# One loop over 128 local attention groups, local rows stored by query tile, pooling rows loaded as f32 and added in pairs on GpSimd

### Which function is being tuned?

```python
local  = _local_attention(heads(q), heads(k), heads(v))       # q, k, v = split(x @ qkv_w + qkv_b)
pooled = x.reshape(B, 64, 256, D).mean(axis=2)                 # every core needs all of x
rk, rv = split(pooled @ rkv_w + rkv_b)
remote = latent_attention(x @ rq_w + rq_b, rk, rv) @ rout_w + rout_b
gate   = sigmoid(local @ gl_w + remote_h @ gr_w)
x = layernorm(x + (gate * local + (1 - gate) * remote_h) @ out_w + out_b)
x = layernorm(x + shared_ffn(x) + routed_ffn(x))               # 16 experts, 4 of them a row
```

### What does the change do?

Slots give way to one loop over 128 groups, G from 0 to 131: scores of G, transposes of G - 3, values of G - 4 and the projection units of the next chunk beside them, with no drained iterations at a chunk's end. `tails` moves to G = 8, 40 and 72. The first scores of a chunk wait for its keys only, its first values for all values. `local_sb` holds four query tiles, and each is stored once its 8 groups are done (16 stores of 256 KB for 4 of 1 MB), in a scratch layout by query tile. The pooling loads keep f32 (1 MB each, ring of three), are issued by SyncE and take two neighbouring tiles of 128 rows; GpSimd adds the two into bf16 `pair_sum`, and TensorE does two matmuls a pair instead of four. The first 4 pairs still come ahead of the groups; then 18 per 32 groups, and the last 6 at every second group up to G = 108.

```diff
-        for c in range(4):                                   # GpSimd, before
...
-            for j in range(0 if c == 0 else 16 * c - 8 + RN, 64 if c == 3 else 16 * c + 8 + RN):
-                if j >= RN:
-                    e.wait_ge(pool_mm, j - RN + 1)
-                e.dma_start(out=ring[:, j % RN], in_=R3(d["x_all"])[:, j:j + 65:64, :]
-                            ).then_inc(s_ring[j % RN], 16)
+        def add_pair(j):                                     # GpSimd
+            e.wait_ge(s_ring[j % RN], 16 * (j // RN + 1))
+            if j >= 2:
+                e.wait_ge(pool_mm, j - 1)
+            e.tensor_tensor(out=pair_sum[:, j % 2, :], in0=ring[:, j % RN, 0, :], in1=ring[:, j % RN, 1, :],
+                            op=OP.add).then_inc(pair_ok, 1)
...
+        for j in range(64):
+            if j == 6:
+                e.wait_ge(s_xfm[0], 64)
+                own_rows(3)
...
+            add_pair(j)

+        def store(Q):                                        # SyncE
+            e.wait_ge(pv_ev, 8 * (Q + 1))
+            e.dma_start(out=d["local_sp"][:, Q], in_=local_sb[:, Q % 4]).then_inc(k.s_locsp[Q % 4], 16)
+        def pair(j):
+            if j >= RN:
+                e.wait_ge(pair_ok, j - RN + 1)
+            e.dma_start(out=ring[:, j % RN], in_=R3(d["x_all"])[:, 2 * j:2 * j + 2, :]
+                        ).then_inc(s_ring[j % RN], 16)
         turn(1)
-        turn(2)
-        store(0)
-        turn(3)
-        for c in range(1, 4):
-            store(c)
+        e.wait_ge(s_rqw, 16)
+        for j in range(64):
+            if j == 5:
+                turn(2)
+            if j == 28:
+                turn(3)
+            for Q in range(12):
+                if j == 13 + 9 * Q // 2:
+                    store(Q)
+            pair(j)
+        for Q in range(12, 16):
+            store(Q)

         def pool_pair(j):                                    # TensorE
-            e.wait_ge(s_ring[j % RN], 16 * (j // RN + 1))
-            m0 = (j // 2) % 32
-            for h in range(2):
-                for b in range(2):
...
+            e.wait_ge(pair_ok, j + 1)
+            h, m0 = divmod(j, 32)
+            for b in range(2):
+                o = 64 * h + 32 * b
+                m = e.matmul(ps_pool[o:o + 32, :], zpool[:, 32 - m0:64 - m0],
+                             pair_sum[:, j % 2, b * 512:(b + 1) * 512], start=(m0 == 0), stop=(m0 == 31))

+        for G in range(NG + 4):                              # TensorE; ScalarE and VectorE alike
+            if G < NG:
+                scores(*divmod(G, 32))
+            if 3 <= G < NG + 3:
+                turns(*divmod(G - 3, 32))
+            if G >= 4:
+                values(*divmod(G - 4, 32))
+            for c, j, kind in units_beside(G):
+                unit(c, j, kind)
+            for j in pairs_beside(G):
+                pool_pair(j)
+            if G == 112:
+                latents()
```

More of the change, by code:

```diff
@@ L36 @@
           ("corr_in", [128, 16]), ("rc_in", [128, 496]), ("lo_in", [128, 256])]
-SCRATCH = [("local_sp", [128, 8, 2048], BF16), ("y1_sp", [16, 128, 1024], F32),
+SCRATCH = [("local_sp", [128, 16, 8, 128], BF16), ("y1_sp", [16, 128, 1024], F32),
            ("hs_sp", [16, 128, 16, 128], BF16),
@@ L46 @@
 CONSTS_LATE = [("vbrep", [128, 1024]), ("rvb", [128, 256])]
-CONSTS_GE0 = [("zpool", [128, 64]), ("maskA0B", [128, 512]), ("sides", [128, 256]), ("pickA", [128, 128])]
+CONSTS_GE0 = [("zpool", [128, 64]), ("maskA0B", [128, 512]), ("sides", [128, 256])]
 class Kern:
@@ L90, in declare @@
     k.s_outw, k.s_routerw = k.sem("outw_ld"), k.sem("routerw_ld")
-    k.s_locsp = k.sem("locsp")
+    k.s_locsp = [k.sem(f"locsp{i}") for i in range(4)]
     k.s_gu = [k.sem(f"gu_ld{i}") for i in range(4)]
@@ L100 @@
 CST_ALL = 16 * (len(CONSTS_SP) + len(CONSTS_SP0))
-GEC_ALL = 16 * (len(CONSTS_GE) + len(CONSTS_GE0))
+GEC_ALL = 16 * (len(CONSTS_GE) + len(CONSTS_GE0) + 1)
 Y1ST_ALL = 16 * 8
@@ L112 @@
 NL = len(LATER)
-RN = 4
+RN = 3
 NCG = 6
@@ L156, in phase0 @@
     xfmh = v_sb[1][:, 2, :].rearrange("p (n m) -> p n m", n=8)
-    local_sb = S("local_sb", [128, 8, 512], BF16)
-    ring = S("ring", [128, RN, 2, 1024], BF16)
+    local_sb = S("local_sb", [128, 4, 8, 128], BF16)
+    ring = S("ring", [128, RN, 2, 1024], F32)
+    pair_sum = S("pair_sum", [128, 2, 1024], BF16)
+    pickA = v_sb[1][:, 0, 0:128]
     p_b = S("p_b", [128, 2, 256], BF16)
@@ L164, in phase0 @@
     rvv = S("rvv", [128, 4, 2], F32)
-    pooledlm = S("pooledlm", [128, 512], BF16)
+    pooledlm = q_sb[0][:, 0, :]
     ps_pool = PS("ps_pool", [128, 512], F32)
@@ L182, in phase0 @@
     tail_cp = k.sem("tail_cp")
-    pool_mm, plm = k.sem("pool_mm"), k.sem("plm")
+    pool_mm, plm, pair_ok = k.sem("pool_mm"), k.sem("plm"), k.sem("pair_ok")
     sc_mm, mx, ex, nm = (k.sem(n) for n in ("sc_mm", "mx", "ex", "nm"))
@@ L188, in phase0, with units_beside, pairs_beside @@
     dve_to = lambda n: max(v for _, v in PR[:n + 1])
-    ITER = 32 + 4
-    def units_of(slot, i):
-        if slot > 3:
+    keys_to = lambda c: pr_base(c) + (25 if c == 0 else 15)
+    NG = 128
+    def units_beside(G):
+        c, i = divmod(G, 32)
+        if c > 2:
             return []
-        kinds = proj_units(slot)
+        kinds = proj_units(c + 1)
         n = len(kinds)
-        if slot == 0:
-            return list(enumerate(kinds)) if i == 0 else []
         lo, hi = n * i // 32, n * (i + 1) // 32
-        return [(j, kinds[j]) for j in range(lo, hi)] if i < 32 else []
+        return [(c + 1, j, kinds[j]) for j in range(lo, hi)]
+    def pairs_beside(G):
+        done = lambda n: 4 + (18 * n // 32 if n < 96 else 54 + min(6, (n - 96) // 2))
+        return range(done(G), done(G + 1))
     def gpsimd_p0(e):
@@ L215, in gpsimd_p0, with own_rows @@
             e.dma_start(out=t[nm_][:], in_=d[nm_ + "_in"]).then_inc(k.s_gec, 16)
+        e.dma_start(out=pickA, in_=d["pickA_in"]).then_inc(k.s_gec, 16)
         e.memset(t["epsv"][:], 1e-5).then_inc(k.s_eps, 1)
-        for c in range(4):
[L218 to L225, removed]
+        def own_rows(c):
+            e.dma_start(out=xown[:], in_=R3(d["x_own"][c * 512:(c + 1) * 512, :])).then_inc(s_xown, 16)
+        def add_pair(j):
[4 more added lines that the diff above has]
+                            op=OP.add).then_inc(pair_ok, 1)
+        e.wait_ge(x0_mm, 10)
+        own_rows(1)
+        e.wait_ge(s_xfm[1], 64)
+        own_rows(2)
+        for j in range(64):
+            if j == 6:
+                e.wait_ge(s_xfm[0], 64)
+                own_rows(3)
+            if j == 31:
                 e.wait_ge(s_xfm[1], 128)
@@ L249, in turn @@
                                       ).then_inc(s_xfm[c % 2], 16)
[L251 to L254, removed]
-        turn(1)
-        turn(2)
-        store(0)
-        turn(3)
-        for c in range(1, 4):
-            store(c)
-        e.wait_ge(k.s_locsp, 64)
+        def store(Q):
[6 more added lines that the diff above has]
+                        ).then_inc(s_ring[j % RN], 16)
+        turn(1)
+        e.wait_ge(s_rqw, 16)
[10 more added lines that the diff above has]
+            store(Q)
+        for s in k.s_locsp:
+            e.wait_ge(s, 64)
     def tensor_p0(e):
@@ L273, in pool_pair @@
         def pool_pair(j):
-            e.wait_ge(s_ring[j % RN], 16 * (j // RN + 1))
-            m0 = (j // 2) % 32
-            for h in range(2):
-                for b in range(2):
-                    o = 64 * h + 32 * b
-                    m = e.matmul(ps_pool[o:o + 32, :], zpool[:, 32 - m0:64 - m0],
-                                 ring[:, j % RN, h, b * 512:(b + 1) * 512], start=(j == 0), stop=(j == 63))
+            e.wait_ge(pair_ok, j + 1)
[4 more added lines that the diff above has]
+                             pair_sum[:, j % 2, b * 512:(b + 1) * 512], start=(m0 == 0), stop=(m0 == 31))
             m.then_inc(pool_mm, 1)
@@ L341, in scores @@
             if g == 0:
-                n = pr_base(c + 1) - 1
-                e.wait_ge(pr_act, act_to(n))
-                e.wait_ge(pr_dve, dve_to(n))
+                e.wait_ge(pr_act, act_to(keys_to(c)))
                 if c >= 1:
@@ L368, in values @@
             qt, f = divmod(g, 8)
+            if g == 0:
+                e.wait_ge(pr_dve, dve_to(pr_base(c + 1) - 1))
             if G >= 1:
@@ L399, in tensor_p0 @@
         first_turns(0, 8)
[L400 to L422, removed]
+        for j, kind in enumerate(proj_units(0)):
+            unit(0, j, kind)
+        e.wait_ge(k.s_gec, GEC_ALL)
+        e.wait_ge(bd_zero, 1)
+        for j in range(4):
+            pool_pair(j)
[9 more added lines that the diff above has]
+            for j in pairs_beside(G):
+                pool_pair(j)
+            if G == 112:
+                latents()
     def scalar_p0(e):
@@ L483, in take_values @@
             e.wait_ge(pv_mm, G + 1)
[L484 to L506, removed]
-                    m.then_inc(pr_act, 1)
[L508 to L516, removed]
```

(84 more changed lines are left out.)

### Where does the old version spend its time?

One profiled execution on the slowest core, in us unless ns is written; L12 is line 12 of the kernel. 1 busy time (PEld: TensorE's weight loads), 2 busy tenths in 40 slices (PEclk: granted clock), 3 DMA queues, 4 the chain that ended last, 5 costly groups with the idle time before them and its releaser, 6 DMA issues. The chain is left out here.

```text
span 1491.1 us, 23210 instructions; the slowest of 8 cores (1445.0 to 1491.1 us)
## 1 busy us (share of the span) xinstructions
PE 1136.7 (76%) x6255; PEld 515.6 (35%) x6255; DVE 744.5 (50%) x1772; ACT 557.8 (37%) x1311; POOL 270.6 (18%) x306
## 2 busy tenths in 40 slices
PE   5688789888464554876977999958999995649774
PEld 2333333333131122332333444424555553213331
DVE  4036666767572625363744565412333331228887
ACT  3326356474342141534344111124555552201222
POOL 3011011111002012010112002012222221073420
PEclk9799999999555776987999999979999998778996
DMA  9989989797708987474776999498777679899995
GB/s 149 159 112 143 116 141 137 128 127 130 107 2 184 183 174 138 105 167 114 156 169 128 167 180 188 111 249 269 231 235 234 234 217 187 268 306 312 324 327 197
DMA packets 139961, 268.50 MB, mean 180 GB/s; under 512 B 23792, under 2 KB 77808, under 8 KB 138816
## 3 DMA queue, kind: packets, MB, share of 16 engines
q0 software_dynamic: 61728, 141.26, 54.0%
q1 hardware_dynamic: 78112, 125.74, 28.5%
HBM read 275.84 MB, written 91.75 MB: 247 GB/s over the span
## 5 line engine op out<-in xcount | busy, mean ns | idle before, releaser
L1547 PE MATMUL ps<-sdw,hsr 128*128 128x512 bf16 x512 | 128.1, 411 | 42.6 <-issue 23.0
L1475 PE MATMUL ps<-wxs,xT 128*128 x632 | 155.2, 390 | 3.4 <-DMA wxs<-wb_sp 2.4
L475 ACT ACTIVATE p_b<-ps_sc,mn_sb 128x128 bf16<-128x128 f32 x256 | 91.6, 363 | 148.4 <-DVE mn_sb L558 148.1
L286 PE MATMUL ps_pr<-xfm,qkvw 128*128 128x512 bf16 x512 | 127.4, 399 | 5.1 <-DMA qkvw<-qkv_w 5.1
L1321 POOL DMA_INDIRECT xr<-y1b_sp,tok x79 | 74.8, 947 | 282.5 <-PE tr L1484 216.1
L1795 DVE TENSOR_TENSOR h<-sg,ps 128x256 bf16<-128x256 bf16 x79 | 33.3, 421 | 167.9 <-ACT sg L1571 129.0
L1475 PE MATMUL ps<-wxs,hT 128*128 x316 | 86.8, 400 | 38.0 <-DVE yb L1809 35.2
L232 POOL DMA_DIRECT2D ring<-x_all x64 | 45.0, 706 | 296.0 <-PE ps_pool L279 284.9
L1547 PEld LDWEIGHTS ps<-sdw,hsr 128*128 128x128 bf16 x512 | 52.3, 104 | 118.8 <-issue 69.3
L555 DVE COPY_PREDICATED ps_sc<-pick,ps_sc 128x256 f32<-128x256 uint32 x128 | 54.5, 426 | 72.6 <-PE ps_sc L352 72.5
L1584 ACT COPY yb<-ps 128x512 f32<-128x512 f32 x79 | 46.3, 586 | 112.9 <-DMA ys_sp<-yb 73.9
(11 more groups left out here) (227 smaller groups left out, 1899.7 us busy)
## 6 DMA issues: line engine op xcount, KB each, us to landing
ys_sp<-yb SPq DMA_DIRECT2D x79, 512.0 KB
ring<-x_all POOLq DMA_DIRECT2D x64, 512.0 KB, 10.4
wb_sp<-wx_in POOLq DMA_DIRECT2D x16, 768.0 KB, 8.0
wxs<-wx_in POOLq DMA_DIRECT2D x12, 768.0 KB, 42.5
xres<-x_own SPq DMA_DIRECT2D x16, 512.0 KB, 8.4
y_sp<-y1f SPq DMA_DIRECT2D x16, 512.0 KB, 7.0
hsr<-hs_sp SPq DMA_DIRECT2D x16, 512.0 KB
y1r<-y_sp SPq DMA_DIRECT2D x16, 512.0 KB
```

Source lines behind the costliest of these rows:

```text
L286: i = e.matmul(out, lhs(kk), rhs(kk), start=(kk == 0), stop=(kk == 7))
L475: a = e.activation(out=p_b[:, G % 2, hh * 128:(hh + 1) * 128], in_=ps_sc[G % 2][:, hh * 256 + 128:hh * 256 + 256], func=AF.Exp, bias=mn_sb ...
L1475: m = e.matmul(out, x, wxs[at // 512][:, bass.DynSlice(off, 512)], start=start, stop=stop)
L1547: m = e.matmul(psd[T % 2][nh][:], hsr[:, T % 4, c, :], sdw[:, c, nh * 512:(nh + 1) * 512], start=(c == 0), stop=(c == 15))
```

### What were the times without the change?

| | before |
|---|---|
| median of 3 runs | 1485.58 us (1478.28 to 1487.65) |
| profiled execution, its own time | 1492.6 us |
| its span, slowest core | 1491.1 us |
| granted TensorE clock of that core, mean | 0.869 |
| TensorE / VectorE / ScalarE / GpSimd busy | 76% / 50% / 37% / 18% |
| software queue: packets, MB, share of 16 engines | 61728, 141.26, 54.0% |
| hardware queue: packets, MB, share of 16 engines | 78112, 125.74, 28.5% |
| `ring<-x_all` loads: count, KB each, us to landing | 64, 512.0, 10.4 |

### What did the forecast say?

In phase 0 TensorE was taken to set the pace for three quarters of attention, VectorE in the last chunk. 9 + 8 + 5 + 3 - 3 = 22 us off 1485.6 gave about 1463 us, range 1438 to 1494 us.

### Did it help?

Change in run time: +1.7%.

| | before | changed |
|---|---|---|
| median, slowest core | 1486.19 us (4 runs) | 1512.62 us (4 runs) |
| ratio changed / before, 95% interval | | 1.0174 [1.0135, 1.0214] |
| profiled span | 1491.1 us | 1507.7 us |
| first score matmul, mean of 8 cores | 95.6 us | 104.2 us |
| last `local_sb` copy (end of phase 0), mean of 8 cores | 446.0 us | 474.9 us |

The kernel got slower by 1.7%, about 26 us. All of it is there when phase 0 ends, 28.9 us later (474.9 - 446.0), and the first matmul of phase 1 starts 25.7 us later (452.0 to 477.7, means of the 8 cores). A few executions, one of the changed kernel's four (1566.76 us) among them, ran in a slower state at a lower granted clock; the medians count them, the ratios leave them out.

A forecast was written before the change was run, and what follows sets the result against it.

The forecast's parts named there:

- GpSimd alone keeps up: Pooling in phase 0: a pair is wanted every 5 us or so, an addition on GpSimd takes 2.35 us.
- VectorE and the queue being disturbed: Phase 0: a cost of 3 us, charged for the added pooling loads and pair additions.
- three drained chunk boundaries: Between chunks of phase 0: removing the drained boundaries saves 3 us each, 9 us.
- pooling pairs crowded into the last chunk: Last chunk of phase 0: spreading its twelve pooling pairs over 108 groups removes most of the wait, 8 us.
- other waits on loads: Rest of phase 0: 5 us more saved from TensorE's 27.5 us of waits for pooling loads.
- the smaller last store: Between the phases: only 256 KB left to store instead of 1 MB, saving 3 us of TensorE's 6.01 us idle.
- halving the pooling matmuls would save little: Pooling on TensorE: little saved, as four matmuls run side by side in about 0.44 us.
- The rival: Pooling ring of three: 6 us a pair, TensorE waits 1 us for 60 pairs, about 1524 us; slower by over 1%: 0.18.

The follow-up runs named there:

- the loop alone: Against the kernel before: only the single loop over 128 groups and the 16 small stores, with the old bf16 pooling and no GpSimd addition; 1467.31 us, ratio 0.9870.
- narrow additions: Against the changed kernel: GpSimd adds only columns 0 to 63 of each pair, the rest stays zero; 1460.98 us, ratio 0.9822 to the kernel before.

### Why was the prediction wrong?

The forecast was 1463 us, 22 us faster; measured were 1512.6 us, 1.7% slower than before (1.0174 [1.0135, 1.0214]). The main cause is that VectorE's normalizations wait while GpSimd adds a pair: one of them took 438 ns instead of 256 on the slowest core, 50 us more over all 256 (53.9 to 103.7 us, mean of the cores). With the additions cut from 1024 to 64 columns and all else kept, the waits were gone (53.8 us) and the kernel took 1461.0 us, 1.8% faster than the one before; so the additions' length costs some 52 us, 41 of them seen in the profiled runs at the end of phase 0.

**The step that failed** is "GpSimd alone keeps up", with 3 us charged for VectorE and the queue being disturbed. GpSimd did keep up: TensorE waited 9.7 us for pair sums. But the term for VectorE was some 50 us. The prediction took an addition's 2.35 us as time of GpSimd alone and did not ask what VectorE does in it. Every group has two bf16 scalings from SBUF to SBUF, and such an instruction started during an addition waited at least for its end: a pair of them took 1.14 us instead of 0.42 when started 1.42 us into it. A normalization is in the middle of the chain that TensorE's value matmuls wait for (51.9 us, 5.2 before).

The Trainium skill, page "SBUF — State Buffer", section "Who interferes with whom", states that `tensor_scalar` can run in a mode that uses the port pair VectorE shares with GpSimd, that the first of the two holds the pair for its whole instruction while the other is fully blocked, and that TensorE and ScalarE never wait on it. This case's traces agree for VectorE and ScalarE: 1.14 us for 0.42 on VectorE, and 394 ns, 421 at most, for the same scaling moved to ScalarE. In one point they differ. Read for one GpSimd instruction after another, that rule would let a waiting normalization in when the current one ends. But with each addition cut into eight pieces of 0.45 us, one waited 6.5 us through a string of pieces, and in the changed kernel one waited 5.18 us through two whole additions. The measurement decides.

**The start** had no term at all. The first score matmul came 8.6 us later on average (95.6 to 104.2), since four pairs are wanted ahead of the groups and the f32 loads, behind the weights and with three buffers, bring the third and fourth late (waits of 4.80 and 3.32 us). With all pairs placed beside the groups the first score came 9.9 us earlier again, but the kernel took 1524 us, with 13 us more of slow normalizations: this edit did not take the cost back.

**The gains** came in part. The prediction counted 9 us for three drained chunk boundaries, 8 us for pooling pairs crowded into the last chunk, 5 us for other waits on loads and 3 us for the smaller last store, 25 us in all. The loop and the stores alone, with the old pooling, gained 1.3%, some 19 us (8 to 30 by the interval), of which the profiled runs place only 13. The starts of VectorE's maximum of each group, as means of the 8 cores, split the gain within phase 0. The three steps across a boundary shrank by 9.6 us (19.2 to 9.6) and the last chunk 11.5 (75.5 to 64.0), as forecast or better. But the first three chunks grew by 11.9 us (249.2 to 261.1), an offset that had no term. The 5 us for other waits on loads turned into a loss, and most of that offset seems to be this: outside the last chunk TensorE waited 11.5 us for loads before and 21.6 us with the loop alone, on the slowest cores, and with f32 loads and narrow additions, where those waits are short, the three chunks took 248.7 us. The idle time between the phases fell from 6.14 to 2.86 us in the changed kernel, the 3 us counted. That halving the pooling matmuls would save little was right: they were busy for 28.4 us before and 27.2 us after.

**The rival** was named with 1524 us, 11 us above what was measured, but for another reason: loads that queue behind transposes in a ring of three, so that TensorE waits 1 us for each of 60 pairs. A load did queue behind four transposes, from 100.8 to 107.3 us, but TensorE waited 9.7 us for pair sums in all, not 60; 1 MB landed in 7.5 us, and with narrow additions the same loads gave 1461 us. The direction was right by a mechanism that did not occur at that size; a larger ring, its natural cure, was not tried, and those 9.7 us are what it could have won in waits. From the first score to the end of phase 0 the kernel with f32 loads and narrow additions took 327.9 us, and the one with the loop alone and bf16 loads 341.2 us. These two differ in the loads, their queue and ring and in the halved matmuls. Together that gained 13 us, and gave back 11.6 at the start; the 13 us are about what TensorE waited less for pooling data beside the groups (4.1 for 16.8 us on the slowest cores).

### What carries over to other kernels?

Work moved to GpSimd is not priced by whether GpSimd keeps up: look first at what VectorE copies or scales from SBUF to SBUF in the same stretch, and charge each hit with the rest of the GpSimd instruction. Short GpSimd instructions lose less than long ones but can still hold VectorE for a whole string. If one engine's instruction grows while its count and shape stay, read the timeline of the others beside it before blaming the transfers.

### What did the runs show of the hardware?

- A VectorE instruction is charged as busy while it waits for GpSimd: the mean of one shape rose from 256 to 438 ns, with a longest of 2.9 us (5.2 on another core), at an unchanged median (254 ns). Only the mean and the maximum give it away. The masked copies and the maxima, which read PSUM, kept their 0.42 us, and so did the reciprocal its 0.155 us. Two other shapes from SBUF to SBUF grew with it: the eight scalings of `rvv` from 263 to 1007 ns, and three copies of `v_sb` from 432 to 1131 ns.
- GpSimd's additions hardly slowed: 2.35 us in the median with VectorE busy beside them, 2.87 us at most. One of 128 columns took 0.45 us and one of 64 columns 0.32 us.
- A load that casts to bf16 is counted here by the bytes it writes. Both kernels read 275.84 MB from HBM, but the DMA engines' total is 268.50 MB before and 302.05 MB with f32 loads: the difference is 512 KB for each of the 64 loads. So 275 GB/s at a DMA share of 1.02, against 156 GB/s at 1.06 before, is in part only this count. What compares is the time to landing of the same 256 rows: 7.5 us for 10.4; queue and ring differ as well, so the cast alone was not measured. The rows from 100 to 120 us, before and changed (busy us of each engine, then TensorE's clock, DMA share and GB/s):

```profile
100.00:120.00 20.00, 15.17 (x87) 6.56 (x88) 10.10 (x38) 7.38 (x28) 2.10 (x3) 0.91 1.06 156
...
100.00:120.00 20.00, 12.40 (x45) 4.44 (x46) 9.86 (x20) 5.18 (x19) 10.66 (x6) 0.74 1.02 275
```
